# Single-tile slots for the chunk weights, and the normaliser's second half one step sooner

**Profile.** The page is one execution under the profiler, slowest core; times in us unless marked ns, Lnnn a source line. Parts: engine busy times, 40 slices in busy tenths (PEclk is TensorE's granted clock), DMA queues, the critical chain, the costliest instruction groups (busy, mean ns, idle before and its releaser), DMA issues.

```text
span 2389.4 us, 31619 instructions
## 1 busy us (share of the span) xinstructions
PE 2035.7 (85%) x10080; PEld 1173.6 (49%) x10080; DVE 1417.3 (59%) x2400; ACT 1000.6 (42%) x1422; POOL 569.0 (24%) x543
## 2 busy tenths in 40 slices
PE   6899999986896899997868999999869779999975
PEld 3444444433683555555634444444337645555554
DVE  5677777854516576662357777777553366566422
ACT  2444444441233666652225444444312245656511
POOL 0000000000000487685110000000000026787832
PEclk7899999999786899998859999999979879999988
DMA  2266665566200000000413656666670000000015
GB/s 87 58 144 144 135 141 136 127 148 163 101 1 5 5 10 5 1 1 28 133 50 77 143 133 139 147 143 144 143 224 2 1 9 5 5 6 1 1 48 151
DMA packets 84844, 187.98 MB, mean 79 GB/s; under 512 B 17697, under 2 KB 46754, under 8 KB 83106
## 3 DMA queue, kind: packets, MB, share of 16 engines
q1 hardware_dynamic: 83650, 183.76, 31.2%
q0 software_dynamic: 1024, 2.10, 0.3%
HBM read 178.47 MB, written 8.91 MB: 78 GB/s over the span
## 4 chain that ended last, share of the span: by engine, by line
PE 44%; DMA 14%; DVE 14%; issue 10%; ACT 9%; SPq 5%; POOL 3%; DVEq 0%; ACTq 0%; POOLq 0%
DMA V<-weight_rows 8%; PE PS L761 5%; DMA weight_rows<-r_rows 5%; PE PS L901 4%; PE PS L941 3%; PE PS L961 3%; PE PS L791 3%; SPq L509 3%; DVE EE L1854 3%; PE PS L944 3%; PE PS L1132 2%; DVE mx L1824 2%; PE PS L856 2%; PE PS L729 2%; POOL Esum L2320 2%
## 5 line engine op out<-in xcount | busy, mean ns | idle before, releaser
L1824 DVE TENSOR_REDUCE mx<-PS 128x8 f32<-128x512 f32 x512 | 330.2, 684 | 191.4 <-PE PS L729 186.8
L1454 ACT ACTIVATE EE<-PS 128x1024 f32<-128x1024 f32 x256 | 262.0, 1023 | 284.2 <-PE PS L751 283.1
L1854 DVE TENSOR_TENSOR EE<-EE,V 128x1024 f32<-128x1024 f32 x256 | 308.9, 1217 | 103.5 <-DMA V<-weight_rows 103.0
L791 PE MATMUL PS<-EE,Vlater 128*64 128x512 f32 x1024 | 281.3, 630 | 70.1 <-DVE EE L1854 69.3
L2320 POOL TENSOR_TENSOR Esum<-Esum,EE 128x512 f32<-128x512 f32 (+3 forms) x320 | 337.0, 1082 | 16.8 <-POOL Esum L2320 10.7
L1956 DVE TENSOR_REDUCE mrow<-PS 128x1 f32<-128x512 f32 (+3 forms) x384 | 206.3, 552 | 128.0 <-PE PS L904 100.4
L2274 POOL TENSOR_TENSOR U<-xn,norm_aff 128x1024 f32<-128x1024 f32 x2 | 4.7, 2355 | 1163.9 <-DVE QA L2245 1163.9
L746 PE MATMUL PS<-QA,KA 128*128 128x512 f32 x512 | 200.3, 473 | 9.0 <-ACT EE L1454 7.9
L729 PE MATMUL PS<-KA,QA 128*128 128x512 f32 x512 | 182.1, 434 | 8.2 <-DVE KB L1808 2.7
L1531 ACT ACTIVATE EE<-PS 128x1024 f32<-128x1024 f32 (+2 forms) x192 | 139.3, 738 | 117.3 <-PE PS L944 114.7
L751 PE MATMUL PS<-QB,KB 80*128 80x512 f32 x512 | 164.7, 403 | 0.0
(11 more groups left out here) (304 smaller groups left out, 3433.8 us busy)
## 6 DMA issues: line engine op xcount, KB each, us to landing
V<-weight_rows SPq DMA_DIRECT2D x512, 256.0 KB, 5.0
EE<-in_w SPq DMA_DIRECT2D x48, 192.0 KB, 2.7
V<-in_Wg SPq DMA_DIRECT2D x4, 1024.0 KB, 6.2
EE<-in_Wu SPq DMA_DIRECT2D x4, 1024.0 KB, 11.4
EE<-in_Wd SPq DMA_DIRECT2D x4, 1024.0 KB, 13.3
sorted_out<-U SPq DMA_DIRECT2D x12, 256.0 KB, 3.1
wo<-in_wo SPq DMA_DIRECT2D x5, 512.0 KB, 4.1
wq_s<-in_wq SPq DMA_DIRECT2D x17, 128.0 KB, 2.9
```

Of the source, the lines that this page charges most:

```text
L791: mm = pe.matmul(PS[HD * half:HD * half + HD, bank * BANK:(bank + 1) * BANK], V0[i // GH % 2][:, t, :], EE[i % 2][:, t, half * BANK:(half ...
L1454: act.activation(EE[i % 2][:, t, :], banks(0), ACT.Exp, scale=QSCALE).then_inc(s["p2_exp"], 1)
L1824: dve.tensor_reduce(mx[:, t, half * 8:half * 8 + 8], banks(5 + x % 2, BANK).rearrange("p (c k) -> p c k", c=8), AX, ALU.max).then_inc(s["p ...
L1854: dve.tensor_tensor(EE[i % 2][:, t, :], EE[i % 2][:, t, :], weight_ring[a % 2][:, odd, :], ALU.mult).then_inc(p3_mul, 1)
```

**Starting point.**

| | us |
|---|---|
| median of 3 runs | 2394.54 |
| lowest and highest | 2387.73, 2403.1 |
| the profiled execution, time | 2391.32 |
| its span | 2389.4 |
| TensorE busy | 2035.7 (85%) |
| VectorE busy | 1417.3 (59%) |
| ScalarE busy | 1000.6 (42%) |

**Reference program.**

```python
kc = k.reshape(B, NH, C, SPLIT, HD)
vc = v.reshape(B, NH, C, SPLIT, HD)
scores = jnp.einsum('bhqd,bhckd->bhcqk', q, kc) * scale
w = jax.nn.softmax(scores.astype(jnp.float32), axis=-1).astype(q.dtype)
chunk_out = jnp.einsum('bhcqk,bhckd->bhcqd', w, vc)
sum_w = w.sum(axis=-1, keepdims=True)
combined = (chunk_out * sum_w).sum(axis=2)
total = sum_w.sum(axis=2)
out = combined / (total + 1e-09)
```

**Patch.** The ring's memory stays. Its semaphores go from two to four, one for each tile, so that a tile is refilled when the tile four before it has been weighed, and is weighed when its own two transfers have landed. `normaliser_parts` goes from step 1 to step 0 of a head on VectorE, the turn from step 2 to step 1 on TensorE, and the copy to r_rows from step 2 to step 1 on ScalarE. The ordering semaphores of VectorE's conv, slot and routing chains become one (dv_link, with BATCH_STEPS counts a batch), and so do two of GpSimd's (gp_link); those waits have the same places in the order as before. The hunks left out change only these names and counts.

```diff
@@ -53,6 +53,8 @@
 LINK_STEPS = CONV_STEPS + GATE_STEPS + 3
 NORM_STEPS = 5
 ROUTE_STEPS = 20
+GP_STEPS = 1 + GROUPS * (NT - 3)
+BATCH_STEPS = LINK_STEPS + ROUTE_STEPS
 TILES1 = NT + E1
 GROUPS1 = TILES1 // 4
 UNITS1 = SHARED + GROUPS1
@@ -355,7 +356,7 @@
         rb_ps = sem("rb_ps")
         s_rr = sem("s_rr")
         wr_in = sem("wr_in")
-        wt_in = [sem(f"wt_in{i}") for i in range(2)]
+        wt_in = [sem(f"wt_in{i}") for i in range(4)]
         p3_mul = sem("p3_mul")
         res_link = sem("res_link")
 
@@ -500,14 +500,15 @@
 
                         def weight_tiles_in(i, a):
 
-                            if i >= 1 or a >= 2:
-                                sp.wait_ge(p3_mul, 1 + (b * HEADS + i) * NT + 2 * a - 2)
-                                sp.sem_inc(s_held, 1)
-                            for k in range(2):
-                                for odd in range(2):
+                            for odd in range(2):
+                                t = 2 * a + odd
+                                if i >= 1 or t >= 4:
+                                    sp.wait_ge(p3_mul, 1 + (b * HEADS + i) * NT + t - 3)
+                                    sp.sem_inc(s_held, 1)
+                                for k in range(2):
                                     row = weight_rows[i % 2, odd * CQ + 2 * a + k, :]
                                     sp.dma_start(weight_ring[a % 2][HD * k:HD * k + HD, odd, :],
-                                                 row.partition_broadcast(HD)).then_inc(wt_in[a % 2], 16)
+                                                 row.partition_broadcast(HD)).then_inc(wt_in[t % 4], 16)
 
                         sp.wait_ge(cv_dyn, b + 1)
                         sp.dma_start(xn[:, :, :], A["slots"]).then_inc(se_in, 16)
@@ -806,7 +807,7 @@
                             values0(i - 1, t - LAG)
                         if t < LAG and i >= 2:
                             values0(i - 2, t + NT - LAG)
-                        if t == 2 and i >= 1:
+                        if t == 1 and i >= 1:
                             turn_normalisers(i - 1)
                         if t == 3:
                             project_next(i, 0)
@@ -1764,7 +1765,7 @@
 
             def convolution(b):
 
-                step = Chain(dve, cv_sl_link, b * LINK_STEPS)
+                step = Chain(dve, dv_link, b * BATCH_STEPS)
                 dve.wait_ge(cv_ctx, b + 1)
                 dve.tensor_scalar(ctx_b[:, :], banks(2, 1).to_broadcast([P, P]), col[:, 6:7], col[:, 0:1],
                                   ALU.mult, ALU.add).then_inc(cv_pre, 1)
@@ -1849,8 +1850,7 @@
                 def weigh(i, t):
 
                     a, odd = divmod(t, 2)
-                    if odd == 0:
-                        dve.wait_ge(wt_in[a % 2], ((h0 + i) * 2 + a // 2 + 1) * 64)
+                    dve.wait_ge(wt_in[t % 4], ((h0 + i) * 2 + t // 4 + 1) * 32)
                     dve.tensor_tensor(EE[i % 2][:, t, :], EE[i % 2][:, t, :], weight_ring[a % 2][:, odd, :],
                                       ALU.mult).then_inc(p3_mul, 1)
 
@@ -1864,7 +1864,7 @@
                             weigh(i - 1, t - LAG_WEIGH)
                         if t < LAG_WEIGH and i >= 2:
                             weigh(i - 2, t + NT - LAG_WEIGH)
-                        if t == 1 and i >= 1:
+                        if t == 0 and i >= 1:
                             normaliser_parts(step)
                         if i == 0 and t == 2:
                             gates(b)
@@ -2101,15 +2101,15 @@
                         expert_rows((e - 2) // 2)
                 expert_rows(NT - 1)
                 dve.wait_ge(cb_full, b + 1)
-                dve.reciprocal(rsl[:, :], wide[:, :, P]).then_inc(cv_sl_link, 1)
-                dve.wait_ge(cv_sl_link, b * LINK_STEPS + CONV_STEPS + GATE_STEPS + 2)
+                dve.reciprocal(rsl[:, :], wide[:, :, P]).then_inc(dv_link, 1)
+                dve.wait_ge(dv_link, b * BATCH_STEPS + CONV_STEPS + GATE_STEPS + 2)
                 dve.tensor_tensor(xn[:, :, :], wide[:, :, 0:P], rsl[:, :].unsqueeze(2).to_broadcast([P, NT, P]),
-                                  ALU.mult).then_inc(cv_sl_link, 1)
-                dve.wait_ge(cv_sl_link, b * LINK_STEPS + CONV_STEPS + GATE_STEPS + 3)
+                                  ALU.mult).then_inc(dv_link, 1)
+                dve.wait_ge(dv_link, b * BATCH_STEPS + CONV_STEPS + GATE_STEPS + 3)
                 residual(b, 1, xn[:, :, :], rows_of(b, 3))
 
             def experts(b):
-                step = Chain(dve, rt_link, b * ROUTE_STEPS)
+                step = Chain(dve, dv_link, b * BATCH_STEPS + LINK_STEPS)
                 wide = [P, NT, E1]
                 dve.wait_ge(rt_full, b + 1)
                 step.done(dve.tensor_copy(lg[:, :, :], banks(0, NT * E1).rearrange("p (t e) -> p t e", t=NT)))
...
```

More of the change, by code:

```diff
@@ L324, in layer_program @@
         xf_low = sem("xf_low")
-        xfa_link = sem("xfa_link")
         xfa_out = sem("xfa_out")
@@ L331, in layer_program @@
         tr_out = sem("tr_out")
-        cv_sl_link = sem("cv_sl_link")
+        dv_link = sem("dv_link")
         cv_ctx = sem("cv_ctx")
@@ L378, in layer_program @@
         cb_full = sem("cb_full")
-        va_link = sem("va_link")
+        gp_link = sem("gp_link")
         rt_full = sem("rt_full")
-        rt_link = sem("rt_link")
         rt_sig_in = sem("rt_sig_in")
@@ L591, in rows_back @@
                                          y_rows[:, 4 * g:4 * g + 4, :]).then_inc(ye_in, 16)
-                        sp.wait_ge(rt_link, (b + 1) * ROUTE_STEPS)
+                        sp.wait_ge(dv_link, (b + 1) * BATCH_STEPS)
                         sp.sem_inc(s_held, 1)
@@ L1305, in experts @@
                 mm.then_inc(xr_ps, 1)
-                pe.wait_ge(rt_link, b * ROUTE_STEPS + 6)
+                pe.wait_ge(dv_link, b * BATCH_STEPS + LINK_STEPS + 6)
                 pe.matmul(banks(1, E1, P), route["ones"], in_all, start=True, stop=True)
@@ L1748, in gates @@
             def gates(b):
-                step = Chain(dve, cv_sl_link, b * LINK_STEPS + CONV_STEPS)
+                step = Chain(dve, dv_link, b * BATCH_STEPS + CONV_STEPS)
                 dve.wait_ge(s_mod, 1)
@@ L2074, in mixture @@
                 wide = banks(4, 4 * BANK).rearrange("p (t d) -> p t d", t=NT)
-                dve.reciprocal(rsl[:, :], wide[:, :, P]).then_inc(cv_sl_link, 1)
-                dve.wait_ge(cv_sl_link, b * LINK_STEPS + CONV_STEPS + GATE_STEPS + 1)
+                dve.reciprocal(rsl[:, :], wide[:, :, P]).then_inc(dv_link, 1)
+                dve.wait_ge(dv_link, b * BATCH_STEPS + CONV_STEPS + GATE_STEPS + 1)
                 dve.tensor_tensor(slot_tok[:, :, :], wide[:, :, 0:P], rsl[:, :].unsqueeze(2).to_broadcast([P, NT, P]),
@@ L2274, in _ @@
                 pool.tensor_tensor(xfa[:, :, 0:P], xn[:, :, :], norm_aff[:, 0, :].unsqueeze(1).to_broadcast([P, NT, P]),
-                                   ALU.mult).then_inc(xfa_link, 1)
-                pool.wait_ge(xfa_link, b + 1)
+                                   ALU.mult).then_inc(gp_link, 1)
+                pool.wait_ge(gp_link, b * GP_STEPS + 1)
                 pool.tensor_tensor(xfa[:, :, 0:P], xfa[:, :, 0:P], norm_aff[:, 1, :].unsqueeze(1).to_broadcast([P, NT, P]),
@@ L2303, in _ @@
                             if t:
-                                ins.then_inc(va_link, 1)
-                                pool.wait_ge(va_link, (b * GROUPS + g) * (NT - 3) + NT - 2 - t)
+                                ins.then_inc(gp_link, 1)
+                                pool.wait_ge(gp_link, b * GP_STEPS + 1 + g * (NT - 3) + NT - 2 - t)
                         ins.then_inc(s["later"], 1)
@@ L2328, in _ @@
                 pool.sem_inc(s_held, 1)
-                pool.wait_ge(rt_link, b * ROUTE_STEPS + 17)
+                pool.wait_ge(dv_link, b * BATCH_STEPS + LINK_STEPS + 17)
                 pool.sem_inc(s_held, 1)
```

**After the run.** The kernel now needs 2.4% less time.

The changed kernel takes 2340.77 us (median of 5, 2326.48 to 2342.9) against 2398.62 us for the kernel before (median of 5, 2387.73 to 2404.45). The ratio is 0.9757, with a 95% interval of 0.9725 to 0.9789: 57.9 us, or 2.4%, faster. The profiled execution of the changed kernel took 2326.48 us and is the fastest of its five, so its span of 2324.7 us flatters the change a little.

What follows compares the result with a forecast made beforehand. TensorE, the busiest engine, was taken to wait at each head's end for VectorE's multiply, held by transfers. Gains of 16.8, 3.7 and about 4 make 24.5 a batch, less 3.5; twice 21 is 42 us: 2353 us, range 2333 to 2380.

Steps and rivals of the forecast that it cites:

- the transfer bounds each head's end: First attention, both batches: TensorE waits for VectorE's multiply, which waits for weight tiles; VectorE sits 103.0 us before it.
- The gain in the loop: Loop of normaliser rows, weight tiles, multiply, values and chunk sums: 4 to 5 us gained, so the multiply's wait vanishes.
- the sooner normaliser: Rows ready about 2.4 us sooner in a head; the queue should send them about 0.8 us sooner, behind a shorter backlog.
- trade places with its neighbours: The normaliser's 0.7 us on VectorE and TensorE's turn were to swap order with neighbouring work only.
- The strongest way to the other side: Doubled waits and sooner normaliser delay VectorE at a head's start, 0.7 us times 32: 2417 us; slower by over 1%: 0.04.
- fourteen heads: First attention, each batch: TensorE's idle time before the values at a head's end, about 1.2 us each, 16.8 regained.
- the last head: First attention, each batch: TensorE's 3.68 us idle before the values at this head's end, 3.7 us regained.
- the drain: After the last head: VectorE idles 2.42 us before a pair, but its last multiply starts one tile sooner, about 4 us.
- 3.5 off for ScalarE: Deduction per batch from 24.5 us, some 3.5 us, where ScalarE's projection copies bind next.

**Why the prediction was right, and where it was too small.**

**The cause.** The kernel before was held, at the end of each head of the first attention, by a loop: weight rows are written to HBM, read back as broadcast tiles, VectorE multiplies by the first tile, TensorE takes the values and sums the chunks. The change makes it 57.9 us faster (2398.62 to 2340.77 us) because single-tile slots take the transfers out of this loop. With the four single-tile slots alone, the normaliser in its old steps, the kernel took 2339.45 us (ratio 0.9752); with the normaliser's moves alone 2427.57 us (1.0119). In an inner head the transfers that the first multiply waits for landed 23.64 us after the copy of the chunk sums before, and the multiply started at 23.67; now they land at 19.29, and it starts at 22.33, when VectorE comes to it (medians of 26 heads). VectorE's wait for tiles fell from 103.0 to 39.8 us and TensorE's idle time (span less busy) from 353.7 to 309.0.

**That the transfer bounds each head's end** was right: the transfers and their issue had 19% of the chain that ended last, and have 4% now. The gain in the loop, put at 4 to 5 us and so at more than VectorE idles, is also borne out: the awaited transfers land 4.35 us sooner. The forecast time of 2353 us (2333 to 2380) had the sign and the range right, and was 12 us too slow.

**What the two parts bring** was half wrong. The prediction let the sooner normaliser send the rows 0.8 us sooner, and 0.8 was measured (11.07 to 10.27 us after the copy of the sums). But with that taken back the time is the same: the sooner write stands right behind the last old tile and takes 4.08 us until the first new tiles can be issued, against 2.78 us when it goes out later, 1.6 us after the last old tile's issue has ended. The two more than cancel: with the sooner write the first new tiles go out 0.5 us later (14.34 against 13.84). Nor does the normaliser's second half only trade places with its neighbours, as the prediction had it: the multiply that frees the second old tile ends 8.91 us after the copy instead of 8.27, and that tile's refill waits for it. Of the single-tile slots, either half is enough for an inner head: with the landing told by pairs again the awaited transfers land at 21.31 us, with the refill by pairs again at 21.41, both before VectorE comes to the multiply at 22.3 (2347.66 and 2350.15 us, ratios 0.9789 and 0.9783).

The rows' wait fits the queue. The Trainium skill, "DMA: Bandwidth & Descriptors", section "Queues, rings and completion order", says that each DMA engine consumes a queue's descriptors in ring order; the three times from the write to the first new tiles (5.19 us in the kernel before, with a whole pair issued just in front, 4.08 and 2.78) agree.

**The strongest way to the other side**, a delay of VectorE at a head's start of 0.7 us a head that later queue order would not pay back, is what happened with the normaliser alone, though through the queue: the sooner half of the normaliser put the refill of a pair 0.65 us later, and with it the row write, which waits behind the refill, 0.48 us. It cost 1.2%.

**The size.** The prediction gave fourteen heads 16.8 us a batch, the last head 3.7, the drain 4, and took 3.5 off for ScalarE: 21, twice 42. The traces give 22.3 and 17.9 for the fourteen heads, 5.2 and 5.5 for the last, 4.8 and 4.6 for the drain: 60.3 us for both batches. The start came 1.7 us later, as the chunk sums of the very first head ran slow there (5.31 us instead of 3.64), and untouched stages were 6.1 us shorter, which makes the 64.7 us between the two profiled spans. With the four single-tile slots alone the stage between the two attentions shows nothing of this (682.7 against 681.8 us), so the 6.1 us is taken as spread.

As waits, the terms were sized well. TensorE's idle time fell by 16.5 and 13.8 us in the fourteen heads, where 16.8 less 3.5 is 13.3, and by 3.7 and 3.8 us in the last. Whether the deduction is ScalarE's is not shown: what stays at every other head's end, before the change and after it, is TensorE's wait for VectorE's part of the query projection (23.6 and 20.5 us in all). With the 9.4 us of the drains, forecast at 8, these make 47.2 us. The step that fell short is that the prediction priced a wait at its length and had no term for the clock behind it. The other 13.1 of the 60.3 us is the same matmuls of the heads in less time, 8.8 of it in the chunk sums alone. The 23 of 28 heads whose chunk sums took the usual 3.64 us gained 0.98 us in the mean; the five in which they had run slow gained 2.3 to 4.1 (33.78 to 31.49, 33.05 to 28.91), 17.7 us together. The timeline of the first of them, in the kernel before:

```profile
231.06 1.22 DVE L1854 TENSOR_TENSOR EE<-EE,V 128x1024 f32<-128x1024 f32 x1 [3.81 <-DMA V<-weight_rows]
...
232.43 1.08 PE L791 MATMUL PS<-EE,Vlater 128*64 128x512 f32 x4 [2.39 <-DVE EE L1854]
...
233.44 5.34 PE L761 MATMUL PS<-EE,consts 128*32 128x512 f32 x32
```

and the busy times in stretches of 3 us around it (us, then PE, PEld, DVE, ACT, POOL busy, the granted clock, the DMA share, GB/s):

```profile
228.00:231.00 3.00, 2.04 (x13) 1.29 (x11) 0.00 (x0) 2.80 (x4) 0.00 (x0) 1.00 1.03 214
231.00:234.00 3.00, 1.57 (x8) 0.39 (x12) 2.94 (x3) 0.26 (x1) 0.00 (x0) 0.94 0.82 173
234.00:237.00 3.00, 3.00 (x20) 0.87 (x16) 0.01 (x1) 0.00 (x0) 0.00 (x0) 0.50 0.53 142
237.00:240.00 3.00, 2.95 (x23) 1.06 (x16) 0.75 (x2) 0.60 (x1) 0.00 (x0) 0.99 0.91 208
```

The same head in the changed kernel, by the same view:

```profile
226.00:229.00 3.00, 3.00 (x17) 1.48 (x15) 2.29 (x3) 2.80 (x4) 0.00 (x0) 1.00 1.03 232
229.00:232.00 3.00, 3.00 (x30) 0.94 (x32) 0.00 (x0) 0.35 (x1) 0.00 (x0) 1.00 1.04 238
```

TensorE idled for 2.39 us, and the granted clock then stood at 0.50, the 1.2 GHz level, for a whole stretch: the 32 matmuls of the chunk sums took 5.34 us instead of 3.64. In the changed kernel it is 1.00 throughout. Over both batches seven chunk sums ran 8.8 us over the usual 3.64 before; after, only the one of each batch's first head did, 3.3 us together. Not every wait had this price: after 1.92 us of idle time in one head the chunk sums took 4.71 us, after 1.95 us in the next 3.64. The Trainium skill, "TensorE: Matmul & The Clock Gate", Part 1, has two states of the clock, 1.2 and 2.4 GHz, set by how busy the engine has lately been; the trace agrees, with 0.50 and 1.00.

**What stays open.** Telling a tile's landing by itself, with the refill in pairs and the normaliser in its old place, gives 2347.17 us (0.9761); with landing and refill both by pairs the kernel is still at 0.9920. Of the step between, the finer wait is the cause, as nothing else differs. The 0.8% that is left was not isolated: the order of a pair's four transfers (tile by tile instead of half by half) is the likely source, as with the same issue times the pair landed 0.42 us sooner. The finer wait was not tried with the old order, in which the third of the four transfers completes the first tile: it landed at 22.50 us in the kernel before, by an estimate from its trace just too late for a multiply at 22.3.

**What to carry to other kernels.**

Tell the consumer of the first piece of a transfer as soon as that piece has landed: a wait for a pair made every head wait for transfers that it did not need yet, and a semaphore for each slot removed it without more memory. When two changes each suffice to clear a wait, their gains do not add, and with one of them undone the time hardly moves: undo both as well before calling either worthless. A producer moved sooner brings nothing while the queue that carries its output is busy: look at what is issued just before it, and at what that issue waits for.

**What the runs showed of the hardware.**

The price of a wait before TensorE was more than the wait. After an idle time of 2.39 us the clock went to the 1.2 GHz level and the next 3.64 us of work took 5.34. With the normaliser's moves alone the tiles landed only 0.60 us later, yet the kernel took 34.1 us more in the median (2427.57 against 2393.46 us), and chunk sums over their usual length added up to 25.5 us against 8.8.

The reads behind a row write of four transfers, which wait for it to land, were issued 5.19, 4.08 or 2.78 us after it (medians of 26 heads). Each time four reads of old tiles had been issued before it on the same queue, but nearer to it or farther off: all four in the last 2.7 us in the kernel before, two of them in the last 1.3 us in the changed kernel, and none in the last 1.6 us with the four single-tile slots alone.
